# Graph network on one core: attention coefficients and column numbers read from PSUM by the vector engine

## The chip, the core and the metric

One core of a Trainium2 chip. The metric is the device time of one execution in microseconds, the median of several runs.

## The reference, cut to what matters

Four graph layers over the same 3125 nodes and 100000 edges (sorted by target), each followed by a residual and a layer norm. The change touches the first two of the three attention layers inside the last one:

```python
def _gat_layer(x, src, dst, W, a_src, a_dst, b, heads, concat):
    h = (x @ W).reshape(n, heads, -1)                 # 8 heads of 64
    al_src = jnp.sum(h * a_src[None], axis=-1)
    al_dst = jnp.sum(h * a_dst[None], axis=-1)
    e = jax.nn.leaky_relu(al_src[src] + al_dst[dst], NEG_SLOPE)
    emax = jax.ops.segment_max(e, dst, num_segments=n)
    ex = jnp.exp(e - emax[dst])
    den = jax.ops.segment_sum(ex, dst, num_segments=n)
    alpha = ex / (den[dst] + 1e-16)
    out = jax.ops.segment_sum(h[src] * alpha[:, :, None], dst, num_segments=n)
    out = out.reshape(n, -1) if concat else out.mean(axis=1)
    return out + b
```

## The kernel before, in words

The edges are cut into tiles of 128, the nodes into 25 windows of 128. A "visit" is one tile of edges with one window of targets; there are V = 808 visits, in NB = 202 batches of BATCH = 4. The phases run one after the other (`PHASES`): sums over a matrix of edge counts, dense products, the pass "norm" (the relational layer), and two passes "att8" (the attention layers with eight heads), each behind the dense product that writes its table. The time before and after an att8 pass belongs to other phases.

In an att8 pass the engines work side by side, each through its own list, batch by batch (`loop_turns`: four batches, then a loop whose turn is six batches), and keep to each other by semaphores:

- **POOL** issues one gather per visit (line 638): 128 rows of 528 fp32 (512 features and 16 factors) from `att_table` into one of 12 row slots of `rows_g`. Before the gather of visit n it waits until visit n - 12 has been weighted.
- **SP** loads the targets of each batch (line 546).
- **DVE**, in `visit`: `turn_onehot` of batch b makes a one-hot for looking up (L1634); then `weigh_rows` of batch b - 1 makes the one-hots for summing (L1665: column numbers `iota_col` against `visit_dst`, 128x512), after waiting until the sums of two batches earlier are done; adds up what PE looked up (L1639, from PSUM); waits for the four gathers; multiplies the gathered factors by those looked up (L1670); takes the larger of the two slopes as the coefficient (L1672, 128x32, into the tail of `rows_w`); and multiplies the gathered rows by their coefficients, two visits at a time (L1676, 128x1024, twice a batch). Each L1676 counts up `weighted` by two.
- **PE**, in `visit`: `look_up` of batch b (L1066, four matmuls into bank 4 or 5), then `sum_rows` of batch b - 1 (L1084): for each visit two matmuls of 260 columns into the banks 0 to 3, each of which stands in the trace as two rows, so 16 rows a batch. Before each it waits for `weighted`, before every second visit also for `sums_free`. Window numbers and banks come from a packed list, by register arithmetic.
- **ACT** copies a window's sums out when its last visit is summed, and clears the banks (`sums_free`).

An att8 pass uses the banks 0 to 5 of PSUM; 6 and 7 lie idle. `pass_begun`, counted up by DVE, lets POOL, ACT and SP begin a pass.

Of the kernel before, what the change touches and what calls it, by code (L numbers as in the profile page):

```python
# [29 lines left out]
ALU = mybir.AluOpType  # L30
# [3 lines left out]
P = 128  # L34
# [4 lines left out]
HEADS, HID = 8, 64  # L39
HC = HEADS * HID  # L40
HALF = (HC + HEADS) // 2
N_LOOP = 625
WINDOWS = -(-N // P)
# [5 lines left out]
BATCH = 4  # L49
V = -(-(TILES + WINDOWS - 1) // BATCH) * BATCH  # L50
NB = V // BATCH
# [3 lines left out]
AT_ONCE = 2  # L55
# [41 lines left out]
def gained(kind, what):  # L97

    if kind == "pass":
        out = {"sum_ready": V, "weighted": V, "sums_free": WINDOWS + 2, "onehot_turned": NB, "looked_up": NB, "joined": NB,  # L100
               "factor_made": 2 * NB if what == "norm" else NB, "coef_made": NB, "window_out": WINDOWS if what == "norm" else 2 * WINDOWS}
        out.update({f"gathered{s}": len(range(s, V, ROW_SLOTS)) * 16 for s in range(ROW_SLOTS)})
        out.update({f"targets_loaded{r}": len(range(r, NB, 3)) * 16 for r in range(3)})
        return out
    if kind in ("conv", "blocks"):
        return {}
    out = {"tile_staged": W, "tile_transposed": W, "tile_copied": W, "product_ready": W, "product_copied": W}
    if DENSE[what][2]:
        out["row_stored"] = W // 2 * 16
    return out  # L110
# [7 lines left out]
def gnn_kernel(nc, a, out):  # L118
    ctx = ExitStack()
    with ctx:  # L120
# [8 lines left out]
        def sem(name):  # L129
            if name not in sems:  # L130
                sems[name] = ctx.enter_context(nc.semaphore(name))
            return sems[name]
# [13 lines left out]
        iota_col = sb("iota_col", [P, P])  # L146
# [153 lines left out]

        banks = ps("banks", [P, RING, 512])
        ps_sum, ps_tail, ps_t, ps_v = (banks[:, 2 * k:2 * k + 2, :] for k in range(4))

        BIAS = {}
        for k, name in enumerate(["L0_gnn_b1", "L0_gnn_b2", "L1_gnn_bias", "L2_gnn_b_self", "L2_gnn_b_neigh",
# [834 lines left out]
        def _(dve):  # L1140
            steps = 0

            def step(ins):

                nonlocal steps
                steps += 1
                ins.then_inc(sem("dve_step"), 1)
                dve.wait_ge(sem("dve_step"), steps)
# [280 lines left out]
            for phase, (kind, what) in enumerate(PHASES):  # L1429
# [155 lines left out]
                elif kind == "blocks":  # L1585
# [33 lines left out]
                            close_block(j - 2)  # L1619
                    dve.sem_inc(sem("result_made"), 1)  # L1620
                elif kind == "pass":
                    dve.sem_inc(sem("pass_begun"), 1)  # L1622

                    def of_batch(values, b):

                        here = values[:, b * BATCH:(b + 1) * BATCH] if isinstance(b, int) else values[:, bass.ds(b * BATCH, BATCH)]
                        return here

                    def turn_onehot(b, s, r, turn):
                        dve.wait_ge(sem(f"targets_loaded{r}"), at[f"targets_loaded{r}"] + turn * 16 + 16)  # L1630
                        if later(b, 2):

                            dve.wait_ge(sem("looked_up"), at["looked_up"] + b - 1)
                        dve.tensor_scalar(onehot_t[:, s, :], targets_f[:, r, :], iota_part[:, 0:1], None, ALU.is_equal).then_inc(sem("onehot_turned"), 1)  # L1634

                    def join_look_up(b, s, n_values):

                        dve.wait_ge(sem("looked_up"), at["looked_up"] + b + 1)
                        dve.tensor_reduce(looked_up[:, :, 0:n_values],  # L1639
                                          banks[:, 4 + s, 0:BATCH * 3 * n_values].rearrange("p (b c v) -> p b v c", b=BATCH, c=3), AX, ALU.add  # L1640
                                          ).then_inc(sem("joined"), 1)
                        dve.wait_ge(sem("joined"), at["joined"] + b + 1)

                    def weigh_onehots(b, s, r, turn):

                        dve.tensor_tensor(rel_hot[:, :, :], iota_rel[:, :, :], of_batch(visit_type, b).unsqueeze(2).to_broadcast([P, BATCH, R]),
                                          ALU.is_equal).then_inc(sem("factor_made"), 1)
                        join_look_up(b, s, R)
                        dve.wait_ge(sem("factor_made"), at["factor_made"] + 2 * b + 1)
                        dve.tensor_tensor(factor[:, :, 0:R], rel_hot[:, :, :], looked_up[:, :, 0:R], ALU.mult).then_inc(sem("factor_made"), 1)  # L1650
                        dve.wait_ge(sem("factor_made"), at["factor_made"] + 2 * b + 2)
                        dve.tensor_reduce(coef[:, :], factor[:, :, 0:R], AX, ALU.add).then_inc(sem("coef_made"), 1)  # L1652
                        if later(b, 2):

                            dve.wait_ge(sem("sum_ready"), at["sum_ready"] + b * BATCH - BATCH)
                        dve.wait_ge(sem("coef_made"), at["coef_made"] + b + 1)
                        for k in range(BATCH):
                            dve.tensor_scalar(onehot[:, s, k, :], iota_col[:, :], visit_dst[:, bass.ds(b * BATCH + k, 1)], coef[:, k:k + 1],  # L1658
                                              ALU.is_equal, ALU.mult).then_inc(sem("weighted"), 1)

                    def weigh_rows(b, s, r, turn):
                        if later(b, 2):

                            dve.wait_ge(sem("sum_ready"), at["sum_ready"] + b * BATCH - BATCH)
                        dve.tensor_tensor(onehot[:, s, :, :], iota_col[:, :].unsqueeze(1).to_broadcast([P, BATCH, P]),  # L1665
                                          of_batch(visit_dst, b).unsqueeze(2).to_broadcast([P, BATCH, P]), ALU.is_equal)
                        join_look_up(b, s, 2 * HEADS)
                        for k in range(BATCH):
                            dve.wait_ge(sem(f"gathered{r * BATCH + k}"), at[f"gathered{r * BATCH + k}"] + turn * 16 + 16)
                        dve.tensor_tensor(factor[:, :, :], rows_g[:, r * BATCH:(r + 1) * BATCH, HC:ROW], looked_up[:, :, :], ALU.mult).then_inc(sem("factor_made"), 1)  # L1670
                        dve.wait_ge(sem("factor_made"), at["factor_made"] + b + 1)
                        dve.tensor_tensor(rows_w[:, s, :, HC:HC + HEADS], factor[:, :, 0:HEADS], factor[:, :, HEADS:2 * HEADS], ALU.max  # L1672
                                          ).then_inc(sem("coef_made"), 1)
                        dve.wait_ge(sem("coef_made"), at["coef_made"] + b + 1)
                        for k in range(0, BATCH, AT_ONCE):
                            dve.tensor_tensor(rows_w[:, s, k:k + AT_ONCE, 0:HC].rearrange("p b (h c) -> p b h c", h=HEADS),  # L1676
                                              rows_g[:, r * BATCH + k:r * BATCH + k + AT_ONCE, 0:HC].rearrange("p b (h c) -> p b h c", h=HEADS),
                                              rows_w[:, s, k:k + AT_ONCE, HC:HC + HEADS].unsqueeze(3).to_broadcast([P, AT_ONCE, HEADS, HID]), ALU.mult
                                              ).then_inc(sem("weighted"), AT_ONCE)

                    weigh = weigh_onehots if what == "norm" else weigh_rows

                    def visit(b, s, r, turn):
                        turn_onehot(b, s, r, turn)
                        if later(b, 1):
                            weigh(b - 1, 1 - s, (r - 1) % 3, turn - (r == 0))

                    loop_turns(dve, visit, lambda b, s, r, turn: weigh(b - 1, 1 - s, (r - 1) % 3, turn - (r == 0)))
                    dve.wait_ge(sem("sums_free"), at["sums_free"] + WINDOWS + 2)
                    dve.wait_ge(sem("sum_ready"), at["sum_ready"] + V)  # L1690
                elif kind == "dense":
                    chunks, cols, to_table = DENSE[what]
                    source = {"rel": x_cur, "self": x_cur, "h1": x_cur, "h2": wide, "h3": wide}[what]

                    def stage(w, s, turn, last):
                        if later(w, 2):

                            dve.wait_ge(sem("tile_transposed"), at["tile_transposed"] + w - 1)
                        dve.tensor_copy(tile_in[:, s:s + 1, 0:chunks * P], source[:, bass.ds(w, 1), 0:chunks * P]).then_inc(sem("tile_staged"), 1)
                    loop_tiles(dve, lambda: None, stage)  # L1700
                    dve.wait_ge(sem("product_copied"), at["product_copied"] + W)
# [44 lines left out]
```

## Time and profile before

| what | value |
|---|---|
| median of 3 runs | 5546.24 us (5542.59 to 5552.71) |
| the profiled execution | 5544.04 us, its span 5542.2 us |
| mean granted TensorE clock | 0.857 |
| busy shares of the span | PE 72%, DVE 63%, POOL 48%, ACT 17% |
| chain that ended last, by engine | PE 29%, POOL 25%, issue 20%, DVE 14%, DMA 5%, ACT 5% |
| gathers from `att_table` | 1616, 1726.9 us of POOL |

The shares are averages over twelve phases with different limits. The two att8 passes lie at about 2615 to 3738 us and 3918 to 5044 us of the span; what bounds them has to be read there.

### The profile page before, as it was taken

What the parts mean: (1) busy time and instruction counts of PE and PEld (TensorE: products, weight loads), DVE (VectorE), ACT (ScalarE), POOL (GpSimd) and SP (SyncE); (2) the same over time, 40 slices, a digit from 0 to 9 for tenths busy, and PEclk for the clock granted to TensorE, in tenths of its full rate; (3) what the DMA queues carried; (4) which work ended last, traced back from release to release, by engine and by line L of the source; (5) the groups of instructions that cost most, each with busy time, mean ns of one, the idle gap of its engine ahead of it and who ended that gap; (6) DMA issues with size and microseconds to landing.
All of it is one profiled execution on the core that took longest, in us unless ns stands there. A gap on an engine that the chain in (4) does not pass through costs nothing.

```text
span 5542.2 us, 99930 instructions
## 1 busy us (share of the span) xinstructions
PE 3978.5 (72%) x18840; PEld 2931.8 (53%) x18841; DVE 3506.7 (63%) x8759; ACT 936.8 (17%) x2494; POOL 2666.5 (48%) x2488
## 2 busy tenths in 40 slices
PE   6555557995555555495888888875788888884787
PEld 3321115864444444384666666654566666663787
DVE  8969994214444444434777777764577777777698
ACT  8702452020000000023000000002000000001553
POOL 0000000006777777401777777760577777772343
PEclk9979999995555555597999999997899999997899
DMA  2001236752333333262777777760577777772233
GB/s 58 2 2 52 90 117 259 275 203 70 78 77 77 76 76 76 80 261 89 222 220 223 219 221 222 221 192 32 173 221 222 220 220 220 221 221 80 104 129 102
DMA packets 329494, 820.44 MB, mean 148 GB/s; under 512 B 66784, under 2 KB 186544, under 8 KB 316593
## 3 DMA queue, kind: packets, MB, share of 16 engines
q0 software_dynamic: 155136, 489.97, 31.2%
q1 hardware_dynamic: 174257, 329.20, 17.7%
q8 instruction: 53, 0.87, 0.1%
q14 instruction: 48, 0.39, 0.0%
HBM read 748.34 MB, written 70.61 MB: 148 GB/s over the span
## 4 chain that ended last, share of the span: by engine, by line
PE 29%; POOL 25%; issue 20%; DVE 14%; DMA 5%; ACT 5%; DVEq 1%; ACTq 0%; SPq 0%; POOLq 0%
POOL arena L638 25%; PE banks L1084 9%; PE banks L961 7%; DMA arena<-att_table,visit_src 3%; PE banks L1066 3%; PE banks L1125 3%; PE banks L939 3%; DVE arena L1160 2%; DVE arena L1381 2%; DVE arena L1592 1%; DVE x_cur L1426 1%; DVE arena L1595 1%; DVE arena L1676 1%; ACT arena L685 1%; ACT arena L690 1%
## 5 line engine op out<-in xcount | busy, mean ns | idle before, releaser
L1084 PE MATMUL banks<-arena 128*128 128x260 f32 (+1 forms) x8080 | 1997.9, 407 | 326.0 <-issue 193.7
L638 POOL DMA_INDIRECT arena<-att_table,visit_src x1616 | 1726.9, 1069 | 522.6 <-issue 476.7
L1084 PEld LDWEIGHTS banks<-arena 128*128 128x128 f32 x8080 | 1598.5, 220 | 562.6 <-issue 383.5
L638 POOL DMA_INDIRECT arena<-rel_table,visit_rel_row x808 | 768.6, 951 | 1524.2 <-DVEq L1622 1259.4
L1676 DVE TENSOR_TENSOR arena<-arena 128x1024 f32<-128x1024 f32 x808 | 953.8, 1222 | 41.9
L1066 PE MATMUL banks<-parts,arena 128*128 x2424 | 460.0, 195 | 555.0 <-issue 322.5
L1066 PEld LDWEIGHTS banks<-parts,arena 128*128 128x128 bf16 x2424 | 235.1, 98 | 927.2 <-issue 923.1
L794 ACT ACTIVATE arena<-banks 128x260 f32 (+3 forms) x125 | 40.2, 363 | 3200.4 <-PE banks L1084 3200.4
L1639 DVE TENSOR_REDUCE looked_up_values<-banks 128x64 f32<-128x192 f32 (+1 forms) x606 | 191.2, 315 | 529.2 <-PE banks L1066 529.2
L1670 DVE TENSOR_TENSOR factor<-arena,looked_up_values 128x64 f32<-128x64 f32 x404 | 94.1, 233 | 567.2 <-DMA arena<-att_table,visit_src 567.1
L939 PE MATMUL banks<-arena 128*128 128x400 f16 x1184 | 278.6, 344 | 202.5 <-DVE arena L1381 114.0
L1381 DVE TENSOR_SCALAR arena<-iota_c,za 128x400 f16<-128x400 f16 x1184 | 324.4, 314 | 0.0
L939 PEld LDWEIGHTS banks<-arena 128*128 128x128 f16 x1184 | 70.1, 98 | 411.0 <-issue 409.5
L1665 DVE TENSOR_TENSOR arena<-iota_col,visit_dst 128x512 f32<-128x512 f32 x404 | 274.2, 679 | 0.1
L1658 DVE TENSOR_SCALAR arena<-iota_col,visit_dst,coef 128x128 f32<-128x128 f32 x808 | 226.4, 352 | 39.4 <-DVE coef L1652 38.9
L1378 DVE TENSOR_TENSOR arena<-iota,za 128x256 f16<-128x256 f16 x592 | 245.6, 415 | 0.3 <-DVE banks L1370 0.2
L601 POOL TENSOR_TENSOR arena<-uf,arena 128x3200 f32<-128x3200 f32 x25 | 153.4, 6140 | 184.6 <-DMA arena<-target_rows 184.6
L1634 DVE TENSOR_SCALAR arena<-arena,iota_part 128x512 bf16<-128x512 f16 x606 | 231.1, 381 | 10.1 <-DMA arena<-visit_rows 10.1
L856 PE MATMUL banks<-arena 128*128 128x200 f16 x792 | 163.4, 360 | 86.1 <-ACT arena L690 84.7
L1039 PE MATMUL banks<-arena,ones 128*128 128x128 f32 x1250 | 159.0, 292 | 63.4 <-DVE arena L1595 63.3
L1039 PEld LDWEIGHTS banks<-arena,ones 128*128 128x128 f32 x1250 | 154.6, 206 | 68.6 <-DVE arena L1595 41.6
L727 ACT ACTIVATE arena<-arena,uf 128x128 f32<-128x128 f32 x625 | 185.2, 387 | 18.0 <-DMA arena<-target_rows 14.2
(281 smaller groups left out, 3930.4 us busy)
## 6 DMA issues: line engine op xcount, KB each, us to landing
arena<-c_matrix SPq DMA_DIRECT2D x36, 3200.0 KB, 10.7
arena<-visit_rows SPq DMA_DIRECT2D x606, 128.0 KB
arena<-c_matrix SPq DMA_DIRECT2D x28, 1600.0 KB, 7.0
c_matrix<-arena SPq DMA_DIRECT2D x200, 200.0 KB, 1.9
arena<-att_table,visit_src POOLq DMA_INDIRECT x1616
rel_table<-arena SPq DMA_DIRECT2D x26, 512.0 KB, 2.6
att_table<-arena SPq DMA_DIRECT2D x52, 256.0 KB, 2.0
arena<-rel_table,visit_rel_row POOLq DMA_INDIRECT x808
```

What stands on the lines that cost most here:

```text
L638: pool.indirect_dma_start(rows_g[:, n % ROW_SLOTS, 0:cols], None, table, bass.IndirectOffsetOnAxis(ap=index[:, n:n + 1], axis=0)).then_inc ...
L939: last = pe.matmul(banks[:, bass.ds(bank, 1), 0:C_COLS], lo_hot[:, k, b, :], key_hot[:, k, b, :], start=False, stop=True, skip_group_check ...
L961: last = pe.matmul(banks[:, g % 2, 0:n * P], rows_of[:, h, 0:D], counts[:, 0:n * CW_BLOCK, h, :], start=(h == 0), stop=(what == "mean" and ...
L1039: last = pe.matmul(into, pe_rows, weights[:, :, h, :], start=(h == 0), stop=(j >= LOOP_W and h == WINDOWS - 1))
L1066: last = pe.matmul(banks[:, 4 + s, k * n_values:(k + 1) * n_values], onehot_t[:, s, k * P:(k + 1) * P], values[:, bass.ds(found[k], 1), 0: ...
L1084: last = pe.matmul(flat_banks[:, bass.ds(bank_of[k] + 512 * x, cols)], onehot[:, s, k, :], row, start=False, stop=True, skip_group_check=True)
L1378: dve.tensor_tensor(lo_hot[:, k, :, :], iota_16[:, :].unsqueeze(1).to_broadcast([P, CB, P]), c_lo[:, bass.ds(n, 1), :].rearrange("p v b -> ...
L1381: last = dve.tensor_scalar(key_hot[:, k, b, :], iota_c[:, :], c_key[:, bass.ds(n, 1), b:b + 1].rearrange("p v b -> p (v b)"), None, ALU.is ...
L1634: dve.tensor_scalar(onehot_t[:, s, :], targets_f[:, r, :], iota_part[:, 0:1], None, ALU.is_equal).then_inc(sem("onehot_turned"), 1)
L1658: dve.tensor_scalar(onehot[:, s, k, :], iota_col[:, :], visit_dst[:, bass.ds(b * BATCH + k, 1)], coef[:, k:k + 1], ALU.is_equal, ALU.mult) ...
L1665: dve.tensor_tensor(onehot[:, s, :, :], iota_col[:, :].unsqueeze(1).to_broadcast([P, BATCH, P]), of_batch(visit_dst, b).unsqueeze(2).to_br ...
L1676: dve.tensor_tensor(rows_w[:, s, k:k + AT_ONCE, 0:HC].rearrange("p b (h c) -> p b h c", h=HEADS), rows_g[:, r * BATCH + k:r * BATCH + k + ...
```

## The change

In the two att8 passes the coefficients of a batch are written twice: once into PSUM (`coef_ps`, bank 6), once into the tail of `rows_w` as before. L1676 takes them from PSUM. The column numbers 0 to 127 are copied to PSUM (`iota_ps`, bank 7) at the start of each pass, and L1665 takes them from there. `coef_made` counts two a batch. The pass "norm" stays as it was, and the adding up of the looked-up values by DVE, which the words of the change name, stands in the kernel before already.

```diff
-               ... "coef_made": NB, ...
+               ... "coef_made": NB if what == "norm" else 2 * NB, ...
...
+        coef_ps = banks[:, 6, 0:BATCH * HEADS].rearrange("p (b h) -> p b h", b=BATCH)
+        iota_ps = banks[:, 7, 0:P]
...
                 elif kind == "pass":
+                    if what == "att8":
+                        step(dve.tensor_copy(iota_ps, iota_col[:, :]))
                     dve.sem_inc(sem("pass_begun"), 1)
...
-                        dve.tensor_tensor(onehot[:, s, :, :], iota_col[:, :].unsqueeze(1).to_broadcast([P, BATCH, P]),
+                        dve.tensor_tensor(onehot[:, s, :, :], iota_ps.unsqueeze(1).to_broadcast([P, BATCH, P]),
                                           of_batch(visit_dst, b).unsqueeze(2).to_broadcast([P, BATCH, P]), ALU.is_equal)
...
                         dve.wait_ge(sem("factor_made"), at["factor_made"] + b + 1)
+                        dve.tensor_tensor(coef_ps, factor[:, :, 0:HEADS], factor[:, :, HEADS:2 * HEADS], ALU.max).then_inc(sem("coef_made"), 1)
                         dve.tensor_tensor(rows_w[:, s, :, HC:HC + HEADS], factor[:, :, 0:HEADS], factor[:, :, HEADS:2 * HEADS], ALU.max
                                           ).then_inc(sem("coef_made"), 1)
-                        dve.wait_ge(sem("coef_made"), at["coef_made"] + b + 1)
+                        dve.wait_ge(sem("coef_made"), at["coef_made"] + 2 * b + 2)
                         for k in range(0, BATCH, AT_ONCE):
                             dve.tensor_tensor(rows_w[:, s, k:k + AT_ONCE, 0:HC].rearrange("p b (h c) -> p b h c", h=HEADS),
                                               rows_g[:, r * BATCH + k:r * BATCH + k + AT_ONCE, 0:HC].rearrange("p b (h c) -> p b h c", h=HEADS),
-                                              rows_w[:, s, k:k + AT_ONCE, HC:HC + HEADS].unsqueeze(3).to_broadcast([P, AT_ONCE, HEADS, HID]), ALU.mult
+                                              coef_ps[:, k:k + AT_ONCE, :].unsqueeze(3).to_broadcast([P, AT_ONCE, HEADS, HID]), ALU.mult
                                               ).then_inc(sem("weighted"), AT_ONCE)
```

## Rows read from the trace of the kernel before

**Rows 1.** Stages, the two passes: length, busy us (instructions), clock, DMA share, GB/s.
```profile
2614.70:3738.00 1123.30, 925.96 (x4040) 689.53 (x4040) 804.45 (x1416) 34.66 (x102) 862.07 (x808) 0.97 0.76 218
...
3918.00:5044.00 1126.00, 920.47 (x4028) 684.06 (x4029) 807.72 (x1424) 34.05 (x100) 864.86 (x808) 0.97 0.76 218
```

**Rows 2.** Groups by line: count, busy us, mean ns, idle before it, releasers.
```profile
L638 POOL DMA_INDIRECT arena<-att_table,visit_src x1616 | 1726.9, 1069 | 522.6 <-issue 476.7 <-DVEq L1622 30.9 <-DVE arena L1676 14.9
...
L638 POOL DMA_INDIRECT arena<-rel_table,visit_rel_row x808 | 768.6, 951 | 1524.2 <-DVEq L1622 1259.4 <-issue 140.5 <-PE banks L1084 124.4
...
L1670 DVE TENSOR_TENSOR factor<-arena,looked_up_values 128x64 f32<-128x64 f32 x404 | 94.1, 233 | 567.2 <-DMA arena<-att_table,visit_src 567.1
```

**Rows 3.** Line 638 alone: shortest, median and longest duration in ns.
```profile
L638 POOL DMA_INDIRECT arena<-att_table,visit_src x1616: 942/946/1953, 2614.7 to 5035.9; - x180
```

**Rows 4.** Order of time: start us, duration us, engine, line; a long gather beside L1676.
```profile
3106.59 2.36 DVE L1676 TENSOR_TENSOR arena<-arena 128x1024 f32<-128x1024 f32 x2
3107.25 1.38 POOL L638 DMA_INDIRECT arena<-att_table,visit_src  x1 [0.30 <-issue]
```

**Rows 5.** Order of time: the same at two other distances.
```profile
2624.66 2.36 DVE L1676 TENSOR_TENSOR arena<-arena 128x1024 f32<-128x1024 f32 x2
2624.97 1.73 POOL L638 DMA_INDIRECT arena<-att_table,visit_src  x1 [0.30 <-issue]
...
2679.32 2.36 DVE L1676 TENSOR_TENSOR arena<-arena 128x1024 f32<-128x1024 f32 x2
...
2680.33 1.03 POOL L638 DMA_INDIRECT arena<-att_table,visit_src  x1 [0.30 <-issue]
```

**Rows 6.** Order of time, PE: sums of batches in the first pass.
```profile
2686.15 3.77 PE L1084 MATMUL banks<-arena 128*128 128x260 f32 x16 [0.40 <-DVE arena L1676]
...
2696.84 3.77 PE L1084 MATMUL banks<-arena 128*128 128x260 f32 x16 [0.40 <-issue]
...
2702.15 3.77 PE L1084 MATMUL banks<-arena 128*128 128x260 f32 x16 [0.40 <-issue]
...
2708.04 3.77 PE L1084 MATMUL banks<-arena 128*128 128x260 f32 x16 [0.42 <-DVE arena L1676]
...
2718.77 3.55 PE L1084 MATMUL banks<-arena 128*128 128x260 f32 x15 [0.40 <-issue]
```

**Rows 7.** Order of time, DVE: two visits' beginnings, and one weighing.
```profile
2681.59 0.40 DVE L1634 TENSOR_SCALAR arena<-arena,iota_part 128x512 bf16<-128x512 f16 x1
...
2685.83 0.40 DVE L1634 TENSOR_SCALAR arena<-arena,iota_part 128x512 bf16<-128x512 f16 x1
...
2694.58 2.36 DVE L1676 TENSOR_TENSOR arena<-arena 128x1024 f32<-128x1024 f32 x2
```

**Rows 8.** Order of time, PE: longer sums and the next.
```profile
2905.34 5.46 PE L1084 MATMUL banks<-arena 128*128 128x260 f32 x16 [0.42 <-issue]
...
2910.74 3.76 PE L1084 MATMUL banks<-arena 128*128 128x260 f32 x16
```

**Rows 9.** Order of time, PE: first and last sums of each pass.
```profile
2626.14 5.39 PE L1084 MATMUL banks<-arena 128*128 128x260 f32 x16 [4.45 <-DVE arena L1676]
...
3727.98 5.46 PE L1084 MATMUL banks<-arena 128*128 128x260 f32 x16 [2.11 <-DVE arena L1676]
...
3937.09 5.29 PE L1084 MATMUL banks<-arena 128*128 128x260 f32 x16 [3.29 <-DVE arena L1676]
...
5043.23 3.77 PE L1084 MATMUL banks<-arena 128*128 128x260 f32 x16 [2.31 <-DVE arena L1676]
```

**Rows 10.** Groups by line and shape, DVE: busy us, mean ns, idle before.
```profile
L1672 DVE TENSOR_TENSOR arena<-factor 128x32 f32<-128x32 f32 x404 | 77.6, 192 | 13.9
...
L1699 DVE COPY arena<-x_cur 128x128 f32 x66 | 15.0, 227 | 75.1 <-PE banks L1112 75.1
...
L1160 DVE TENSOR_TENSOR x_cur<-x_cur,banks 128x128 f32<-128x128 f32 x25 | 7.0, 280 | 0.1
...
L1160 DVE TENSOR_TENSOR arena<-w_h,arena 128x128 f32<-128x128 f32 x8 | 2.3, 292 | 0.3
```

More of the change, by code:

```diff
@@ L100, in gained @@
         out = {"sum_ready": V, "weighted": V, "sums_free": WINDOWS + 2, "onehot_turned": NB, "looked_up": NB, "joined": NB,
-               "factor_made": 2 * NB if what == "norm" else NB, "coef_made": NB, "window_out": WINDOWS if what == "norm" else 2 * WINDOWS}
+               "factor_made": 2 * NB if what == "norm" else NB, "coef_made": NB if what == "norm" else 2 * NB, "window_out": WINDOWS if what == "norm" else 2 * WINDOWS}
         out.update({f"gathered{s}": len(range(s, V, ROW_SLOTS)) * 16 for s in range(ROW_SLOTS)})
```

## The prediction

> **What bounds the kernel now.** The change touches only the two attention passes ("att8"), so I read the table of stages first: the passes take 1123 and 1126 us of the span, and in both POOL is busy 77% of the time, PE 82%, DVE 72% [rows 1]. No engine is full, so the question is which wait ends last in one batch of four visits. The groups by line come next. POOL's gathers from att_table have a mean of 1069 ns, those of the relational pass, the same instruction, 951 ns; and DVE sits 567 us before L1670 (1.40 us a batch, 404 batches) until a gather lands [rows 2]. So on the face of it POOL is the bound. The view of that one line shows that the mean hides two kinds: the median gather takes 946 ns, the longest 1953 ns [rows 3]. The excess over the median is (1069 - 946) ns x 1616 = 199 us, or 0.49 us a batch.
>
> The order of time then shows which gathers are long. The one at 3107.25 starts 0.66 us after a pair of L1676 began and takes 1.38 us [rows 4]. One that starts 0.31 us into the pair takes 1.73 us, one that starts 1.01 us into it takes 1.03 us [rows 5]. All three end 2.04 us after the pair's start (3108.63 - 3106.59, 2626.70 - 2624.66, 2681.36 - 2679.32); take off an undisturbed 0.95 us and each was let go about 1.09 us after that start, which is where the first of the two L1676 ends (the pair is 2.36 us). The reading: a gather that starts while a long DVE multiplication with two SBUF inputs is running stands until that one is done, once in each batch. POOL's pace is therefore 4 x (0.946 + 0.30 issue) = 5.0 us a batch plus a hold of 0.49, about 5.49.
>
> Last I looked at PE. The sums of a batch (16 matmul rows at L1084) last 3.77 us, but they follow each other at 2686.15, ..., 2696.84, 2702.15, 2708.04, ..., 2718.77 [rows 6]: six batches, one whole turn of the loop, in 32.62 us, **5.437 us a batch**, the turn's end costing 5.89 and the others 5.3 to 5.4. In this stretch nobody holds PE up: the weighing for the sums at 2696.84 began at 2694.58, so its first half was there at about 2695.8, a microsecond early [rows 7]. Sums, four lookups and the gaps called "issue" make up this pace. Nor is it the array's speed: the sums at 2905.34 took 5.46 us for the same sixteen rows, and yet the next sums began 5.40 us later, as after sums of 3.77 us [rows 8]. So PE has a pace of its own, 0.05 us below POOL's. That is the most important number here: POOL's hold is worth 199 us to POOL, and almost nothing to the pass.
>
> **The change, part by part.** (1) L1676 takes its coefficients, and L1665 its column numbers, from PSUM, so each has one SBUF input. If the reading above holds, no gather is held by them, and POOL's pace becomes 5.0 us. What is late next is PE, at 5.437. Both passes have 202 batches, 201 steps from the first sums to the last. The first pass: sums begin at 2626.14, the last ones at 3727.98 and last 5.46 us, to 3733.44: 1107.3 us. At PE's pace it is 201 x 5.437 + 3.77 = 1096.6 us, so 10.7 us less. The second, 3937.09 to 5043.23 + 3.77: 1109.9 us, 13.3 us less [rows 9]. Together -24.0 us. The pace itself has bounds: 5.42 from the shortest steps, (4 x 5.31 + 5.89 + 5.40) / 6 [rows 6, 8], which makes it -31; and 5.46, half way to the 5.482 that the first pass averages now, (3727.98 - 2626.14) / 201, in case six batches without an eviction in their way flatter it, which makes it -15.
>
> (2) One more DVE instruction per batch writes the coefficients to PSUM. L1672, the same operation into SBUF, takes 192 ns [rows 10]; between 0.1 (it overlaps its neighbour, which waits for neither) and 0.3 us (a wait of its own), I take 0.2. A DVE visit without waits is 2685.83 - 2681.59 = 4.24 us [rows 7], so 4.45 us with it: it hides under PE's 5.437 with 1 us to spare, except in the first batch of each pass, where PE waits for it: 2 x 0.2 us. Were that cover gone it would cost 0.2 x 404 = 81 us. Queued behind it on DVE are the two L1676, and PE's sums wait for those.
>
> (3) The copy of the column numbers to PSUM stands in front of the signal that lets POOL start, so it is all on the path: 0.23 us as an SBUF copy of this size [rows 10], 0.3 with its wait, twice: 0.6 us. With (2), +1.0 us.
>
> (4) The PSUM operands change the duration of L1676 and L1665 by little: an addition of 128x128 takes 280 ns with one operand in PSUM, 292 ns with both in SBUF [rows 10]. Bounds: -0.01 us each, and at the upper end the half rate of the third rival. I take 0, the row of the same operation. What those rows don't have is the operand repeated 64 times along the row.
>
> Sum: -24.0 + 1.0 = -23.0 us. The profiled execution took 5544.04 us, 1.8 us above its span and 2.2 below the median of 5546.24; so 5521.0 for such an execution, and **5523 us** for the median, with 5516 to 5532 for PE's pace between its two ends.
>
> The Trainium skill, page "SBUF — State Buffer", section "Who interferes with whom", says that a DVE instruction with two SBUF inputs contends with a GpSimd instruction that reads SBUF, and one with a single SBUF input outside the two-port modes does not; but the same section infers that tensor_tensor doesn't stall the making of descriptors, because that needs the write interface and tensor_tensor takes only the shared read interface. By the first sentence the change lifts the hold; by the second the hold has another cause, and the first rival follows. The rows on the held gathers [rows 4, 5] agree with the first and not with the second, though they can't tell an input of L1676 from its output.
>
> **The rivals.** First, *the hold stays* and moves: it could hang on L1676's output into SBUF or on its length. Then POOL remains the bound, and the extra instruction does harm: DVE starts on the landing of a gather [rows 2], so L1676 comes 0.2 us later against POOL's next gathers, and the held one, let go 1.09 us after L1676's start, is held 0.2 us longer. Price: 0.2 x 404 = 81 us, 5627 us (0.1 to 0.3: 5587 to 5667). It decides from the point where what is left of the hold, with the shift, exceeds 0.49 us; below 0.44 us PE is the bound. For it: all held gathers overlap L1676, and the input is only one of the things L1676 does. Against it: in the relational pass DVE writes SBUF beside the gathers as well, but has no long operation with two inputs, and there the mean is 951 ns [rows 2].
>
> Second, *PE's pace is not its own*. If the gaps called "issue" are waits that the record doesn't show, and shrink when gathers come faster, POOL's 5.0 us sets the pass: -199 + 1 us, 5348. Against it: sums whose weighing was a microsecond early still came at 5.3 to 5.4 us [rows 6, 7].
>
> Third, *reading PSUM with a repeated operand goes at half rate*. A pair of L1676 then takes 2.1 us more and L1665 0.5, a DVE visit 4.45 + 2.6 = 7.1 us, and DVE is the bound: (7.1 - 5.49) x 404, some 650 us more, 6200. It decides from 1.0 us added to a visit. Nothing but the unseen access pattern speaks for it; the PSUM rows speak against it [rows 10].
>
> Fourth, *too little to see*: PE's pace is 5.47 or more with its waits for evictions, or a hold of up to 0.47 us remains. Then 5536 to 5548 us.
>
> **How the numbers follow.** Chances: the forecast 0.72; the hold stays 0.09; POOL's pace 0.05; PSUM at half rate 0.04; too little to see 0.10. 0.2%, or 11 us, is about what a measurement of this kernel can tell from no change. Faster by more: 0.72 + 0.05 = 0.77, of which I move 0.01 to the middle for the forecast's own upper end; within: 0.11; slower: 0.09 + 0.04 = 0.13. The range takes the forecast's own bounds (5516, less 1 if parts 2 and 3 cost nothing) and the fourth case, 5515 to 5548, and leaves out 0.18.
>
> **What would show it.** Right: the gathers of the passes at a mean of 946 to 960 ns; POOL's idle time turning from "issue" to waits for L1676; DVE's wait before L1670 for the gather much shorter, its wait for PE's lookups longer; L1676 still 1.22 us; sums at 5.43 us a batch throughout. Wrong: gathers still at 1.07 us or more (first rival), sums closer than 5.3 us (second), L1676 well above 1.3 us (third). The forecast falls, too, if PE's batches in the changed kernel are longer than 5.437 us with no wait shown: then its pace depends on something that the six batches here didn't meet.

## The result, and the profile after

The changed kernel takes 5515.32 us (median of 5 runs, 5508.81 to 5518.83) against 5546.24 us; the ratio, taken over all runs and not from the two medians, is **0.9939, interval 0.9926 to 0.9953**. The forecast was 5523 us, a ratio of 0.9958, with a range from 5515 to 5548. The median lies at the very edge of that range, and 0.9939 x 5546.24 = 5512.4 us lies 2.6 us below it: the direction and the mechanism came as forecast, the gain was larger.

In the changed kernel the numbers of the lines are 3 to 6 higher: L638 is L641, L1084 is L1087, L1670 is L1675, L1676 is L1682; the new instruction is L1677. The chain that ended last, by engine and by line, from the page of the changed kernel:

```profile
PE 61%; issue 18%; DVE 13%; ACT 5%; DMA 2%; DVEq 1%; ACTq 0%; POOL 0%; SPq 0%; POOLq 0%
PE banks L1087 36%; PE banks L1069 8%; PE banks L964 7%; PE banks L1128 3%; PE banks L942 3%; DVE arena L1384 2%; DVE arena L1163 2%; DVE arena L1595 1%; DVE arena L1598 1%; DVE x_cur L1429 1%; ACT arena L688 1%; ACT arena L693 1%; DVE arena L1381 1%; PE banks L1042 1%; PE banks L859 1%
```

POOL had 25% of this chain before and has nothing now; PE went from 29% to 61%. The sums of the kernel before, and the groups by line of the changed kernel (count, busy us, mean ns, idle before it, releasers):

```profile
L1084 PE MATMUL banks<-arena 128*128 128x260 f32 (+1 forms) x8080 | 1997.9, 407 | 326.0 <-issue 193.7 <-DVE arena L1676 124.7 <-ACT banks L798 3.7
```

```profile
L1087 PE MATMUL banks<-arena 128*128 128x260 f32 (+1 forms) x8080 | 2004.3, 408 | 296.0 <-issue 279.4 <-DVE arena L1682 9.4 <-ACT banks L801 4.5
L641 POOL DMA_INDIRECT arena<-att_table,visit_src x1616 | 1528.0, 946 | 682.3 <-issue 399.5 <-DVE arena L1682 251.1 <-DVEq L1627 31.6
L1682 DVE TENSOR_TENSOR arena<-arena,banks 128x1024 f32<-128x1024 f32 x808 | 949.9, 1217 | 42.2
...
L1675 DVE TENSOR_TENSOR factor<-arena,looked_up_values 128x64 f32<-128x64 f32 x404 | 90.9, 225 | 47.8 <-DVE looked_up_values L1644 18.5 <-DMA arena<-att_table,visit_src 17.9
L1677 DVE TENSOR_TENSOR banks<-factor 128x32 f32<-128x32 f32 x404 | 83.5, 207 | 13.9
```

Against [rows 2]: the gathers fell from 1069 to 946 ns, which is 1726.9 - 1528.0 = 199 us of POOL; POOL now waits 251 us for the weighing to free a slot; DVE's wait for landed gathers fell from 567 to 18 us; and the sums, of whose idle time 124.7 us ended with a weighing before, now wait 9.4 us for it. The view of line 641 alone (shortest, median, longest):

```profile
L641 POOL DMA_INDIRECT arena<-att_table,visit_src x1616: 940/946/1190, 2615.3 to 5001.9; - x180
```

Against [rows 3] the median is the same and the longest fell from 1953 to 1190 ns. A gather that starts inside a pair of weighings, in the order of time of the changed kernel (start us, duration us):

```profile
2624.78 2.35 DVE L1682 TENSOR_TENSOR arena<-arena,banks 128x1024 f32<-128x1024 f32 x2
2625.54 0.94 POOL L641 DMA_INDIRECT arena<-att_table,visit_src  x1 [0.30 <-issue]
```

It starts 0.76 us into the pair and takes 0.94 us; at such distances gathers took 1.03 to 1.73 us [rows 4, 5]. Counted over both passes of the kernel before, 402 gathers start inside the first weighing of a pair; every one takes over 1 us and ends 0.81 to 0.83 us after that weighing. In the changed kernel some 510 start inside a weighing, and none takes over 1 us. A batch of the first pass:

```profile
2805.17 3.77 PE L1087 MATMUL banks<-arena 128*128 128x260 f32 x16 [0.42 <-issue]
...
2805.87 2.35 DVE L1682 TENSOR_TENSOR arena<-arena,banks 128x1024 f32<-128x1024 f32 x2
2807.36 0.94 POOL L641 DMA_INDIRECT arena<-att_table,visit_src  x1 [0.97 <-DVE arena L1682]
...
2810.59 0.70 PE L1087 MATMUL banks<-arena 128*128 128x260 f32 x2 [0.40 <-issue]
```

The weighing for the sums at 2810.59 began at 2805.87, so its first half was there 3.5 us early; POOL, 12 slots ahead, waits for DVE; and PE's step is 5.42 us. The lookups wait for nothing from DVE either: counted in order, a batch's lookups begin 5.8 us (median) after its one-hot is done. From the first sums to the end of the last, the stages of the two passes:

```profile
2626.30:3720.20 1093.90, 921.97 (x4032) 687.43 (x4032) 839.51 (x1608) 32.74 (x96) 755.38 (x800) 0.98 0.77 222
3924.50:5018.40 1093.90, 924.73 (x4032) 689.62 (x4032) 839.60 (x1608) 32.74 (x96) 755.50 (x799) 0.97 0.77 222
```

The same stretches took 1107.3 and 1109.9 us before [rows 9]. The span went from 5542.2 to 5507.5 us, -34.7: -13.4 and -16.0 in the passes, +0.1 ahead of the first, +0.7 between them, and -6.1 behind the second, where nothing was changed.

### The profile page after: what moved, and what is told of

Read it like the earlier page. It is cut to its first block, busy times and chain, and to the rows that moved or that the text cites. A ratio compares the mean times of both kernels' runs of the same rounds, so it can differ in the third digit from the quotient of the medians.

```text
span 5507.5 us, 100732 instructions
## 1 busy us (share of the span) xinstructions
PE 3977.2 (72%) x18840; PEld 2932.7 (53%) x18841; DVE 3584.7 (65%) x9165; ACT 936.5 (17%) x2494; POOL 2465.0 (45%) x2488
## 4 chain that ended last, share of the span: by engine, by line
PE 61%; issue 18%; DVE 13%; ACT 5%; DMA 2%; DVEq 1%; ACTq 0%; POOL 0%; SPq 0%; POOLq 0%
PE banks L1087 36%; PE banks L1069 8%; PE banks L964 7%; PE banks L1128 3%; PE banks L942 3%; DVE arena L1384 2%; DVE arena L1163 2%; DVE arena L1595 1%; DVE arena L1598 1%; DVE x_cur L1429 1%; ACT arena L688 1%; ACT arena L693 1%; DVE arena L1381 1%; PE banks L1042 1%; PE banks L859 1%
## 5 line engine op out<-in xcount | busy, mean ns | idle before, releaser
L1087 PE MATMUL banks<-arena 128*128 128x260 f32 (+1 forms) x8080 | 2004.3, 408 | 296.0 <-issue 279.4
L1087 PEld LDWEIGHTS banks<-arena 128*128 128x128 f32 x8080 | 1603.6, 221 | 533.4 <-issue 351.8
L641 POOL DMA_INDIRECT arena<-att_table,visit_src x1616 | 1528.0, 946 | 682.3 <-issue 399.5
L641 POOL DMA_INDIRECT arena<-rel_table,visit_rel_row x808 | 766.9, 949 | 1526.4 <-DVEq L1627 1258.9
L1682 DVE TENSOR_TENSOR arena<-arena,banks 128x1024 f32<-128x1024 f32 x808 | 949.9, 1217 | 42.2
L1670 DVE TENSOR_TENSOR arena<-banks,visit_dst 128x512 f32<-128x512 f32 x404 | 278.8, 690 | 246.4 <-PE banks L1087 246.4
L1639 DVE TENSOR_SCALAR arena<-arena,iota_part 128x512 bf16<-128x512 f16 x606 | 213.8, 353 | 10.2 <-DMA arena<-visit_rows 10.1
L1203 DVE TENSOR_SCALAR arena<-iota_deg,arena 128x200 f16<-128x200 f16 x792 | 176.8, 265 | 0.1
```

The source lines that it names most:

```text
L641: pool.indirect_dma_start(rows_g[:, n % ROW_SLOTS, 0:cols], None, table, bass.IndirectOffsetOnAxis(ap=index[:, n:n + 1], axis=0)).then_inc ...
L1087: last = pe.matmul(flat_banks[:, bass.ds(bank_of[k] + 512 * x, cols)], onehot[:, s, k, :], row, start=False, stop=True, skip_group_check=True)
L1670: dve.tensor_tensor(onehot[:, s, :, :], iota_ps.unsqueeze(1).to_broadcast([P, BATCH, P]), of_batch(visit_dst, b).unsqueeze(2).to_broadcast ...
```

## The experiments

Theory: the second SBUF input of the weighing held one gather of each batch; without it POOL runs at 5.0 us, and PE's instruction stream, at about 5.4 us, sets the passes. Rivals: the output or the length of the weighing holds the gathers; the one-hots do; PE's pace is the array's, or follows the gathers. Each ratio is against the kernel before on the same chip.

**Only the coefficients in PSUM.**

```diff
-  dve.tensor_tensor(onehot[:, s, :, :], iota_ps.unsqueeze(1).to_broadcast([P, BATCH, P]), ...
+  dve.tensor_tensor(onehot[:, s, :, :], iota_col[:, :].unsqueeze(1).to_broadcast([P, BATCH, P]), ...
```

> The changed kernel with the column numbers of the one-hots read from SBUF as before; only the coefficients of the weighing lie in PSUM. If the weighing's second SBUF input alone held the gathers: gathers from att_table at a mean of 946 to 965 ns and a time within 0.2% of the changed kernel, 5505 to 5525 us. If the one-hots' two SBUF inputs matter as well now that POOL no longer runs in step with DVE (a hold of up to 0.6 us in each batch): a mean of up to 1.09 us, and, as PE's pace leaves 0.43 us a batch, 5515 to 5580 us.

Measured: 5511.19 us, ratio 0.9951 (0.9938 to 0.9965); the passes take 1094.0 and 1094.2 us, as with the whole change. Its gathers, by line:

```profile
L641 POOL DMA_INDIRECT arena<-att_table,visit_src x1616 | 1572.6, 973 | 636.8 <-issue 398.5 <-DVE arena L1680 207.1 <-DVEq L1625 31.2
```

So the one-hots do hold some gathers, 27 ns on the mean, now that POOL no longer starts in step with the weighing: 168 gathers start inside a one-hot, 147 of them take over 1 us; in the kernel before one starts so, and in the changed kernel 111 do, none over 1 us. But POOL has that to spare. The coefficients carry the gain.

**Only the column numbers in PSUM.**

```diff
-  dve.tensor_tensor(onehot[:, s, :, :], iota_col[:, :].unsqueeze(1).to_broadcast([P, BATCH, P]), ...
+  dve.tensor_tensor(onehot[:, s, :, :], iota_ps.unsqueeze(1).to_broadcast([P, BATCH, P]), ...
```

> The kernel before with only the column numbers of the one-hots in PSUM; the weighing reads two SBUF inputs. If the weighing holds the gathers: mean of the gathers 1.05 to 1.08 us and no change of time, 5538 to 5555 us. If the one-hots held them: mean 946 ns and 5510 to 5520 us.

Measured: 5527.65 us, ratio 0.9985 (0.9975 to 0.9995): not the no-change I had written. Its gathers:

```profile
L640 POOL DMA_INDIRECT arena<-att_table,visit_src x1616 | 1711.3, 1059 | 523.5 <-issue 479.5 <-DVEq L1626 31.8 <-DVE arena L1680 12.2
```

The holds are still there, 10 ns shorter than in the trace of before, and the passes are 1099.7 and 1100.4 us. Whether that is its own gain is asked below, by a second trace of the kernel before.

**The extra instruction without the PSUM.** Both copies of the coefficients, and the column numbers, lie in SBUF.

```diff
-        coef_ps = banks[:, 6, 0:BATCH * HEADS].rearrange("p (b h) -> p b h", b=BATCH)
-        iota_ps = banks[:, 7, 0:P]
+        coef_ps = sb("coef_twice", [P, BATCH, HEADS])
```

> The coefficients are written twice, but both times to SBUF, and the weighing reads the second copy; column numbers in SBUF. This is the cost of the change without its gain. If the hold ends a fixed time after the weighing starts, and the weighing starts on the landing of the gathers: the weighing comes 0.11 to 0.2 us later, the held gather is held that much longer (mean of the gathers 1.09 to 1.12 us), 5590 to 5630 us. If the extra instruction is hidden whatever bounds the pass: mean 1.07 us, 5540 to 5555 us.

Measured: 5558.66 us, ratio 1.0041 (1.0028 to 1.0055). The harm that the first rival priced is real, its price was not: 22 us between the medians, where the prediction had 81 and the expectation here 44 or more.

```profile
L640 POOL DMA_INDIRECT arena<-att_table,visit_src x1616 | 1746.3, 1081 | 522.7 <-issue 472.8 <-DVEq L1624 31.0 <-DVE arena L1679 18.9
...
L1679 DVE TENSOR_TENSOR arena<-arena,coef_twice 128x1024 f32<-128x1024 f32 x808 | 953.8, 1222 | 46.0 <-DVE arena L1675 7.2
```

The mean hold grew by 0.012 x 4 = 0.05 us a batch against the first trace of before, and 0.05 x 404 = 20 us; against the second trace, below, whose gathers have a mean of 1060 ns, it grew by 0.08 us, and the passes by 36 us. The second write starts 0.11 us behind the first, not 0.2; that the hold grew by less than this is measured, not explained.

**The weighing's output in PSUM, its inputs in SBUF.** The features of the two layers are left out.

```diff
+                        step(dve.memset(rows_w[:, :, :, :], 0.0))        # once per pass
...
+                            dve.wait_ge(sem("weighted"), before(phase, "weighted") + b * BATCH + k)
-                            dve.tensor_tensor(rows_w[:, s, k:k + AT_ONCE, 0:HC].rearrange(...),
+                            dve.tensor_tensor(banks[:, 6:8, :].rearrange("p b (h c) -> p b h c", h=HEADS),
```

> The kernel before with the weighing's result written to two banks of PSUM in place of SBUF, both its inputs in SBUF; the sums then add rows that were set to zero at the start of the pass, so the features of the two attention layers are left out, the denominators are not. A wait between successive weighings keeps them apart. If the second SBUF input holds the gathers: mean of the gathers 1.05 us or more, 5545 to 5600 us (4 us of clearing in each pass, and some 0.1 us a weighing for the waits). If the output into SBUF held them: mean 946 ns, 5515 to 5530 us.

Measured: 5576.52 us, one run.

```profile
L638 POOL DMA_INDIRECT arena<-att_table,visit_src x1616 | 1742.5, 1078 | 531.7 <-issue 491.8 <-DVEq L1624 39.9
L1679 DVE TENSOR_TENSOR banks<-arena 128x1024 f32<-128x1024 f32 x808 | 996.3, 1233 | 118.7 <-DVE arena L1674 75.8
```

Of the 402 gathers that start inside the first weighing of a pair 400 take over 1 us. With both inputs in SBUF the gathers are held wherever the result goes; with one input in PSUM, the result in SBUF and the same length they are not. It is the second SBUF input. The Trainium skill, page "SBUF — State Buffer", section "Who interferes with whom", says so in its rule on two SBUF inputs, and these runs agree. Its inference there, that tensor_tensor does not stall the making of descriptors, does not hold here: these gathers have a mean of 1078 ns, against 946 in the changed kernel. Which part of a gather stands, its reading of the row numbers or the making of descriptors, no run here separates.

**Half the columns in each summing matmul.** The changed kernel with half of the columns left out, at the same number of instructions.

```diff
-  ... flat_banks[:, bass.ds(bank_of[k] + 512 * x, cols)], onehot[:, s, k, :], row,      # 260 columns
+  ... flat_banks[:, bass.ds(bank_of[k] + (512 + cols - wide_of) * x, wide_of)], ...     # 130 columns
```

> The changed kernel with each of PE's summing matmuls in the attention passes 130 columns wide in place of 260, so half of the columns are left out; the number of PE's instructions, waits and register steps stays. If PE's pace of 5.43 us a batch is that of its instruction stream: no change, 5500 to 5525 us. If it is the time of the columns in the array: the sums take 1.9 us in place of 3.77, POOL's 5.0 us or DVE's 4.45 sets the pass, 5330 to 5360 us.

Measured: 5514.59 us, one run; passes 1092.7 and 1093.6 us. Order of time on PE (sums, then their weight loads, PEld), and the first pass's stage:

```profile
2915.28 2.37 PE L1088 MATMUL banks<-arena 128*128 128x130 f32 x16 [0.40 <-issue]
...
2920.61 3.56 PE L1088 MATMUL banks<-arena 128*128 128x130 f32 x16 [0.40 <-issue]
```
```profile
2915.28 0.99 PEld L1088 LDWEIGHTS banks<-arena 128*128 128x128 f32 x8 [0.49 <-issue]
2916.48 0.98 PEld L1088 LDWEIGHTS banks<-arena 128*128 128x128 f32 x8 [0.22 <-issue]
...
2920.61 3.37 PEld L1088 LDWEIGHTS banks<-arena 128*128 128x128 f32 x16 [0.50 <-issue]
```
```profile
2614.70:3720.00 1105.30, 831.85 (x4038) 686.62 (x4039) 842.16 (x1618) 34.05 (x100) 763.83 (x808) 0.69 0.77 222
```

Sums of 2.37 us in place of 3.77, and the next still begin 5.33 us later. The mean granted clock fell to 0.69 in this pass, so some sums ran at the lower of the two levels (1.2 and 2.4 GHz) and took 3.8 us, and that moved the pass no more than the missing columns did. Nor is it the loading of weights, whose number was kept: the loads of the first sums shown took 0.99 + 0.98 us, those of the next 3.37 us, and the steps behind them are 5.33 and 5.36 us. What is left is PE's instruction stream, its matmuls, waits and register steps as they are issued; the next two changes, which take instructions and loop ends from it, bear this out.

**Half the summing instructions, in the changed kernel and in the one before.** Each leaves half of the columns out.

```diff
-                            for x in range(halves):
+                            for x in ([0] if what == "norm" else [1]):
```

> The changed kernel with only the second of the two summing matmuls of each visit in the attention passes, so half of the columns are left out, and half of PE's summing instructions. PE's batch falls to 3.5 us or less, and the pass shows what is late behind PE: POOL at 5.0 us a batch without holds, 0.43 x 404 = 174 us less than the changed kernel, 5325 to 5350 us.

> The kernel before with the same half of the summing left out. If POOL's pace with its holds is 5.49 us whatever PE does: 5525 to 5550 us, and the change would be worth some 195 us in a kernel whose PE were faster. If the hold was only as long as PE let it be: near 5340 us, as the changed kernel with half the sums.

Measured: the changed kernel 5341.63 us, ratio 0.9652 (0.9637 to 0.9667), passes 1009.2 us each; the kernel before 5533.26 us, ratio 0.9999 (0.9989 to 1.0008). Gathers of the first, of the second, and the second's sums:

```profile
L641 POOL DMA_INDIRECT arena<-att_table,visit_src x1616 | 1528.6, 946 | 523.3 <-issue 398.7 <-DVE arena L1682 92.9 <-DVEq L1627 31.7
```
```profile
L1084 PE MATMUL banks<-arena 128*128 128x260 f32 (+1 forms) x4848 | 1770.7, 535 | 458.1 <-DVE arena L1676 311.9 <-issue 138.9 <-ACT banks L798 4.2
L638 POOL DMA_INDIRECT arena<-att_table,visit_src x1616 | 1716.6, 1062 | 522.6 <-issue 485.6 <-DVEq L1622 31.0 <-DVE arena L1676 6.1
```

This pair shows where the large gain went. With PE out of the way the change is worth 5533.26 - 5341.63 = 192 us, nearly all of POOL's 199; with PE as it is, all but some 15 to 30 us of it is hidden behind PE's instructions. And taking half of the sums from PE alone is worth nothing, because POOL's pace with its holds was the bound.

**PE's loop turned over after 18 batches, and after 66.** In the changed kernel, PE alone, the two passes alone.

```diff
-                    loop_turns(pe, visit, last_sums)
+                    loop_turns(pe, visit, last_sums, 18 if what == "att8" else 6)
```

> The changed kernel with PE's loop in the attention passes turned over after 18 batches in place of 6, so 22 of its 33 loop ends a pass go. If PE's own pace bounds the passes, each loop end saved gives back 5.88 + 5.41 - 2 x 5.33 = 0.63 us: 28 us less than the changed kernel, 5480 to 5490 us. If something else is next to PE within that, less.

> The changed kernel with PE's loop in the attention passes turned over after 66 batches, so 30 of its 33 loop ends a pass go. With 18 batches a turn the passes became 12.3 us shorter each for 22 ends fewer, 0.56 us an end: 30 x 0.56 = 16.8 us a pass, 1077 us each, 33 us in all below the changed kernel. If the longer program makes PE wait for its instructions: more than 1082 us a pass.

Measured with 18: **5496.19 us, ratio 0.9926 (0.9913 to 0.9940)**, the fastest of those that leave nothing out; passes 1081.6 and 1081.7 us, 24.5 us together below the changed kernel in the traces, 0.56 us for each of 44 loop ends, where 0.63 was expected. One loop end remains where three were:

```profile
2927.95 3.77 PE L1087 MATMUL banks<-arena 128*128 128x260 f32 x16 [0.43 <-issue]
...
2933.80 2.45 PE L1087 MATMUL banks<-arena 128*128 128x260 f32 x10 [0.42 <-issue]
```

With 66: 5530.28 us, ratio 0.9997 (0.9988 to 1.0006), passes 1100.3 and 1100.5 us, a loss against 18. A step of this kernel, and the instruction queue on its page:

```profile
2993.77 3.77 PE L1087 MATMUL banks<-arena 128*128 128x260 f32 x16 [0.40 <-issue]
3001.82 0.88 PE L1069 MATMUL banks<-parts,arena 128*128 x3 [4.27 <-issue]
...
3003.47 0.80 PE L1087 MATMUL banks<-arena 128*128 128x260 f32 x1 [0.39 <-issue]
```
```profile
q8 instruction: 184, 3.01, 0.2%
```

The step takes 9.70 us, with 4.27 us in which PE waited for nothing shown; the queue that brings instructions moved 184 packets, against 53 in the changed kernel and 61 with 18 batches a turn. That PE stood waiting for its own program is the likely reading; the packets and the gaps are shown, their connection is not. Two such steps stand in each pass, at the loop's turns, and make some 9 us of the 23 us by which a pass missed the expected 1077; the rest is spread over the other steps, which average 5.42 to 5.43 us, where inside the loop of 18 batches they average 5.35. Why these became longer is not shown.

**The changed kernel, and the kernel before, once more.** Both unaltered.

> The changed kernel unaltered, for a second sample beside the next one on the same chip. If its gain is that of the two passes alone (29 us in the traces) and the phase behind them, which was 6 us shorter in its trace, varies from run to run: 0.9940 to 0.9955 of the kernel before, the two passes 1094 us each again, the rest of the span anywhere from 487 to 504 us. If the rest became shorter by the change: 0.9930 to 0.9940, the rest at 489 us again.

> The kernel before, unaltered, for a second trace of it: how much its passes vary from execution to execution. If the holds depend on where the gathers fall beside the weighings, its passes vary by some us (1100 to 1110 each), the mean of its gathers with them (1.06 to 1.07 us), and the few us by which the kernel with only the column numbers in PSUM was faster are no more than that. If the passes are 1107 and 1110 us again, that kernel's 17 us are its own.

Measured: the changed kernel 5513.13 us, ratio 0.9966 (0.9952 to 0.9979), passes 1093.9 and 1093.9 us, the rest behind them 493.1 us. The kernel before: 5537.02 us, one run, passes 1099.1 and 1103.4 us, the rest 500.4 us. Its gathers:

```profile
L638 POOL DMA_INDIRECT arena<-att_table,visit_src x1616 | 1712.2, 1060 | 522.8 <-issue 484.4 <-DVEq L1622 31.1 <-DVE arena L1676 7.3
```

The changed kernel's passes repeat to a tenth of a microsecond; those of the kernel before don't, by 2217.2 - 2202.5 = 14.7 us, and its gathers took 1726.9 - 1712.2 = 14.7 us less in all: the holds were shorter by as much as the passes. That they vary with how far into the weighing the held gathers start is read from [rows 4, 5]. So the gain in the passes is 29.4 us against the first trace and 14.7 against the second. The column numbers alone, with passes of 2200.1 us in all and gathers of 1059 ns, look no different from this second trace; the 0.15% by which their runs were faster is not explained by it and stays open. And the rest of the span, 486.7 to 503.8 us over the thirteen traces, does not go with the change: it is 500.1 and 503.8 us in the changed kernel with 18 batches a turn and with half the sums, 486.7 and 489.6 us with the coefficients twice in SBUF and with the column numbers alone. So the 6.1 us there in the first trace are not taken as the change's.

## Why the prediction was right, and where it was not

- **The hold and its end: right.** The gathers have a mean of 946 ns, the forecast's 946 to 960. The held gathers' common end 2.04 us after the pair's start gave the hold its place; that it hangs on an input and not on the output could not be told from the rows, as the prediction says, so this step was in part luck; the run with the output in PSUM bears it out.
- **What is late next: right.** PE, at a pace of its own. The stretch in which POOL was ahead in the kernel before [rows 6] showed the pace of the changed kernel: its loop steps are 5.3 to 5.4 us and 5.9 at the loop's end, and a turn of six takes 32.64 us on the mean, where that stretch had 32.62.
- **The term that failed: "201 x 5.437 + 3.77 = 1096.6 us" a pass, -24.0 us for both.** Measured 1093.9, twice, and -29.4. The steps inside the loop are as forecast, but not all 201 are inside it. From the order of time of the changed kernel on PE, at the beginning and at the end of the first pass:

```profile
2626.26 5.26 PE L1087 MATMUL banks<-arena 128*128 128x260 f32 x16 [3.96 <-DVE arena L1682]
...
2631.46 3.75 PE L1087 MATMUL banks<-arena 128*128 128x260 f32 x16
...
2636.02 3.77 PE L1087 MATMUL banks<-arena 128*128 128x260 f32 x16 [0.30 <-issue]
```
```profile
3712.90 7.28 PE L1087 MATMUL banks<-arena 128*128 128x260 f32 x32 [0.43 <-issue]
```

  Ahead of the loop two steps took 2636.02 - 2626.26 = 9.76 us together, 1.1 us less than two at 5.437. Why is not shown; it is not the length of the first sums, since with half the columns these took 3.83 us and the two steps 4.97 + 4.79, again 9.76. And the last sums have no lookups in front of them (the code's `last_sums` issues none), so the last two batches take 7.28 us in one piece and the last step 7.28 - 3.77 = 3.51, 1.9 us less. Together 3.0 us in the first pass, of which the other steps give 0.3 back; in the second the two first steps took 9.99, and it is 0.9 + 1.9. The last step stands in the code, and the first two were to be read in the trace of before, where the sums begin at 2626.14 and, two steps on, at 2635.92.
- **The starting point was taken as fixed, and this took the result out of the range.** The pace's lower bound, 201 x 5.42 + 3.77 = 1093.2 us a pass, did reach the measured passes. But the spans differ by 34.7 us where the sum had 23.0: of the 11.7 us between, 5.4 are the passes', 0.2 those of parts 2 and 3, and 6.1 lie behind the second pass, where nothing was changed. The sum had no term for that, and none for the passes of the kernel before, which vary by 15 us between two traces. Without the 6.1 us the span would have changed by -28.6, which makes 5546.24 - 28.6 = 5517.6 us, inside the range. The kernel before took 5546.24 us in the sample that the forecast starts from and 5533 to 5537 us in the three later ones; the changed kernel took 5515.32 and 5513.13. So the two ratios, 0.9939 and 0.9966, lie on either side of the forecast's 0.9958, and how near the forecast comes to either is in part luck.
- **The extra instruction, the copy and the PSUM operands.** 207 ns, hidden (the weighing is done 3.5 us early), and the weighing 1217 ns, before 1222: as forecast. The +1.0 us ahead of and between the passes is not shown: it was +0.8 against the first trace of before, but in the second trace that kernel begins its first sums 1.4 us later than in the first, and has 1.0 us more between the passes.
- **The rivals.** The hold stays: refuted by the changed kernel itself, where output and length are as before and the hold is gone, and by the run with the output in PSUM; its harm is real where the hold is kept, but 22 us and not 81. PE's pace is not its own: refuted by the changed kernel, whose gathers were 199 us shorter and whose loop steps stayed at 5.3 to 5.4 us; half the columns shows that the pace is not the array's either. Half rate in PSUM: refuted by the 1217 ns. Too little to see: not in either sample.

## What to carry to other kernels

An engine that is seen to stand in the trace is worth its standing time only as far as the next engine's own pace allows: find a stretch where the suspect was ahead, read the others' step there, and count that as the floor, with the steps at the ends of the loop counted apart. Where two engines run in step, trace the kernel before twice and take the width of the range from both: here its passes varied by 15 us, and the gain in them was 15 to 29. Two inputs of VectorE in SBUF can hold GpSimd's gathers; moving the small one to PSUM frees them at the price of one short instruction. Where an engine's own instruction stream is the bound, take instructions and loop ends from it, and watch the instruction queue when the loop's body grows.

## What the runs showed of the hardware that was not expected

A loop of 66 batches, with 184 instruction packets in place of 53, cost 0.56 x 30 = 17 us a pass of expected gain and 6 us more. The short two-input one-hots (0.69 us) hold gathers as well, once these no longer start in step with the weighing: the mean went to 973 ns. Of a pair of weighings only the first held a gather in the kernel before: the held one ends 0.82 us after it, the next starts 0.30 us later, in the last 0.02 us of the second, and takes its usual 946 ns. And a bound that comes from two engines in step varied by 15 us between two traces of the same program, while the bound of one instruction stream repeated to 0.1 us.
